# State-space scan as one stream over batches, with the product with C split between GpSimd and VectorE

### What does this kernel compute?

```python
dt = soft_clamp(softplus(x @ Wdt.T + bdt), 0.001, 0.1, 0.5)
B_param, C_param = x @ WB.T, x @ WC.T
A = -exp(soft_clamp(A_log, -5.0, 5.0, 0.5))
dA = exp(soft_clamp(dt[..., None] * A[None, None], -8.0, 8.0, 0.5))
dB = dt[..., None] * B_param[:, :, None, :]
def step(h, inp):
    dAt, dBt, xt, Ct = inp
    h = dAt * h + dBt * xt[..., None]
    h_norm = sqrt(sum(h * h, axis=(1, 2), keepdims=True))
    h = h * minimum(20.0 / (h_norm + 1e-08), 1.0)
    y = einsum('bdn,bn->bd', h, Ct) + Dp * xt
    return (h, y)
```

### What was edited?

The loop over batches is gone: 64 rows run as one unrolled stream, so that the next batch's rows follow at once, and the reduction of the norm and the copy of `y` come one row into the next batch. The product with C is cut at column 512: ScalarE copies and GpSimd multiplies columns 0 to 511, VectorE multiplies columns 512 to 1023 straight from PSUM, with a new semaphore `hd_done`. TensorE takes up the next row of C after both, and B one row earlier than before.

```diff
-                with pe.Fori(0, B) as b:
...
-                    def outputs_row(n):
-                        pe.wait_ge(c_copied, N_ST * b + n)
...
-                    inputs_row(0)
-                    outputs_row(0)
-                    inputs_row(1)
-                    for n in range(N_ST):
-                        if n + 2 < N_ST:
-                            inputs_row(n + 2)
-                        if n + 1 < N_ST:
-                            outputs_row(n + 1)
-                        if n >= 2:
-                            sum_y(n - 2)
-                        if n:
-                            norm(n - 1)
-                    for n in range(N_ST - 2, N_ST):
-                        sum_y(n)
-                    norm(N_ST - 1)
...
+            NS = B * N_ST
+            PC = 512
+            flat = lambda a: a.rearrange("p c t -> p (c t)")
+            two = lambda a: a.rearrange("p (c t) -> p c t", c=CPB)
+            last = lambda i: i % N_ST == N_ST - 1
+
+
+                def broadcast(row, i, bank, full):
+                    b, n = divmod(i, N_ST)
+                    for c in range(CPB):
+                        ins = pe.matmul(psum[:, bank + c, :], sel[0:96, row + n, :],
+                                        bc[0:96, b * S + c * CH:b * S + (c + 1) * CH], start=True, stop=True)
+                    ins.then_inc(full, 1)
+
+                def inputs_row(i):
+                    if i:
+                        pe.wait_ge(u_done, i)
+                    broadcast(0, i, 0, bb_full)
+
+                def outputs_row(i):
+                    if i:
+                        pe.wait_ge(c_copied, i)
+                        pe.wait_ge(hd_done, i)
+                    broadcast(N_ST, i, 2, cb_full)
+
+                def norm(i):
+                    b, n = divmod(i, N_ST)
+                    if b and n == 0:
+                        pe.wait_ge(norm_read, b)
+                    pe.wait_ge(sq_ready, i + 1)
+                    for c in range(CPB):
+                        ins = pe.matmul(psum[0:1, 4 + c, :], ones_b[:, :], sq[:, i % 2, c * CH:(c + 1) * CH],
+                                        start=n == 0, stop=last(i))
+                    ins.then_inc(sq_used, 1)
+
+                def sum_y(i):
+                    b, n = divmod(i, N_ST)
+                    if b and n == 0:
+                        pe.wait_ge(y_added, b)
+                    pe.wait_ge(hc_done, i + 1)
+                    pe.wait_ge(hd_done, i + 1)
+                    for c in range(CPB):
+                        ins = pe.matmul(psum[:, 6 + c, :], ident[:, :], hc[:, i % 2, c * CH:(c + 1) * CH],
+                                        start=n == 0, stop=last(i))
+                    ins.then_inc(hc_used, 1)
+
+                inputs_row(0)
+                outputs_row(0)
+                inputs_row(1)
+                inputs_row(2)
+                for i in range(NS):
+                    if i + 1 < NS:
+                        outputs_row(i + 1)
+                    if i + 3 < NS:
+                        inputs_row(i + 3)
+                    if i:
+                        norm(i - 1)
+                    sum_y(i)
+                norm(NS - 1)
+                link = Chain(act, t_link)
+
+                def decay_a(i):
+                    b, n = divmod(i, N_ST)
+                    if i >= 2:
+                        act.wait_ge(scan_done, i - 1)
+                    link(act.activation(d_a[:, i % 2, :], dt[:, b * S:(b + 1) * S], ACT.Tanh, scale=a16_f[:, n:n + 1]))
+
+                def decay_b(i):
+                    act.activation(d_a[:, i % 2, :], d_a[:, i % 2, :], ACT.Exp, scale=16.0).then_inc(da_ready, 1)
+
+                def copy_c(i):
+                    act.wait_ge(cb_full, i + 1)
+                    if i >= 2:
+                        act.wait_ge(hc_done, i - 1)
+                    act.activation(c_sb[:, i % 2, 0:PC], flat(psum[:, 2:4, :])[:, 0:PC], ACT.Copy).then_inc(c_copied, 1)
+
+                def squares(i):
+                    act.wait_ge(scan_done, i + 1)
+                    if i >= 2:
+                        act.wait_ge(sq_used, i - 1)
+                    act.activation(sq[:, i % 2, :], h_st[:, i % 2, :], ACT.Square).then_inc(sq_ready, 1)
+
+                def take_y(b):
+                    act.activation(two(y_t[:, b * S:(b + 1) * S]), psum[:, 6:8, :], ACT.Copy).then_inc(y_added, 1)
+
+                decay_a(0)
+                decay_b(0)
+                for i in range(1, NS):
+                    decay_a(i)
+                    copy_c(i - 1)
+                    decay_b(i)
+                    if i > N_ST and i % N_ST == 1:
+                        take_y(i // N_ST - 1)
+                    squares(i - 1)
+                copy_c(NS - 1)
+                squares(NS - 1)
+                take_y(B - 1)
+
+                def inputs(i):
+                    b = i // N_ST
+                    dve.wait_ge(bb_full, i + 1)
+                    if i >= 2:
+                        dve.wait_ge(scan_done, i - 1)
+                    dve.tensor_tensor(two(u_in[:, i % 2, :]), psum[:, 0:2, :], two(dtx[:, b * S:(b + 1) * S]), ALU.mult)\
+                       .then_inc(u_done, 1)
+
+                def scan(i):
+                    dve.wait_ge(u_done, i + 1)
+                    dve.wait_ge(da_ready, i + 1)
+                    if i >= 2:
+                        dve.wait_ge(sq_ready, i - 1)
+                        dve.wait_ge(hc_done, i - 1)
+                    dve.tensor_tensor_scan(h_st[:, i % 2, :], d_a[:, i % 2, :], u_in[:, i % 2, :], 0.0,
+                                           ALU.mult, ALU.add).then_inc(scan_done, 1)
+
+                def read_norm(b):
+                    dve.tensor_reduce(small[0:1, 14, b:b + 1], psum[0:1, 4:6, :], AX.XY, ALU.max).then_inc(norm_read, 1)
+
+                def outputs(i):
+                    dve.wait_ge(scan_done, i + 1)
+                    dve.wait_ge(cb_full, i + 1)
+                    if i >= 2:
+                        dve.wait_ge(hc_used, i - 1)
+                    dve.tensor_tensor(hc[:, i % 2, PC:S], flat(psum[:, 2:4, :])[:, PC:S], h_st[:, i % 2, PC:S], ALU.mult)\
+                       .then_inc(hd_done, 1)
+
+                inputs(0)
+                inputs(1)
+                for i in range(NS):
+                    scan(i)
+                    if i + 2 < NS:
+                        inputs(i + 2)
+                    if i > N_ST and i % N_ST == 1:
+                        read_norm(i // N_ST - 1)
+                    outputs(i)
+                read_norm(B - 1)
+                for i in range(NS):
+                    pool.wait_ge(c_copied, i + 1)
+                    pool.wait_ge(scan_done, i + 1)
+                    if i >= 2:
+                        pool.wait_ge(hc_used, i - 1)
+                    pool.tensor_tensor(hc[:, i % 2, 0:PC], c_sb[:, i % 2, 0:PC], h_st[:, i % 2, 0:PC], ALU.mult)\
+                        .then_inc(hc_done, 1)
```

More of the change, by code:

```diff
@@ L1029, in ssm @@
             sm = (var_ready, stats_ready, h_ready, ht_full, ht_ready)
-            (bb_full, cb_full, u_done, da_ready, scan_done, sq_ready, sq_used, c_copied, hc_done, hc_used, y_added, norm_read,
+            (bb_full, cb_full, u_done, da_ready, scan_done, sq_ready, sq_used, c_copied, hc_done, hc_used, y_added, hd_done, norm_read,
              flag_ready, s_link, t_link, y_ready, yt_full, yt_read) = signals(
-                tag, "bb_full cb_full u_done da_ready scan_done sq_ready sq_used c_copied hc_done hc_used y_added "
+                tag, "bb_full cb_full u_done da_ready scan_done sq_ready sq_used c_copied hc_done hc_used y_added hd_done "
                 "norm_read flag_ready s_link t_link y_ready yt_full yt_read")
@@ L1183, in act_scan @@
+                inputs_row(0)
[11 more added lines that the diff above has]
+                norm(NS - 1)
             def act_scan(act):
-                link = Chain(act, t_link)
@@ L1185, in act_scan @@
                 act.wait_ge(a_done, 1)
                 act.wait_ge(dt_done, 2 * B)
[L1187 to L1206, removed]
-                    act.wait_ge(hc_used, N_ST * (b + 1))
-                    act.activation(seq(y_t, b).rearrange("p (c t) -> p c t", c=CPB), psum[:, 6:8, :], ACT.Copy)\
-                       .then_inc(y_added, 1)
@@ L1211, in dve_scan @@
+                decay_b(0)
[9 more added lines that the diff above has]
+                take_y(B - 1)
             def dve_scan(dve):
-                two = lambda a: a.rearrange("p (c t) -> p c t", c=CPB)
@@ L1214, in dve_scan @@
                 dve.wait_ge(dt_done, 2 * B)
[L1215 to L1235, removed]
-                    dve.wait_ge(sq_used, N_ST * (b + 1))
-                    dve.tensor_reduce(small[0:1, 14, ds(b, 1)], psum[0:1, 4:6, :], AX.XY, ALU.max).then_inc(norm_read, 1)
```

### What does the profiler show before the change?

The page is one execution under the profiler, slowest core; times in us unless marked ns, Lnnn a source line. Parts: engine busy times, 40 slices in busy tenths (PEclk is TensorE's granted clock), DMA queues, the critical chain, the costliest instruction groups (busy, mean ns, idle before and its releaser), DMA issues.

```text
span 3796.2 us, 55528 instructions
## 1 busy us (share of the span) xinstructions
PE 3194.9 (84%) x17784; PEld 1380.6 (36%) x17784; DVE 2570.5 (68%) x5123; ACT 1744.4 (46%) x2260; POOL 408.4 (11%) x327
## 2 busy tenths in 40 slices
PE   4599999899984777558999998999658999999996
PEld 1134434356651222212434434666521222222224
DVE  7677767345556888677777762555678888888843
ACT  1045555623324777311555554332101666666673
POOL 5100000000000455450000000000140000000001
PEclk8589999999996888776999998999865999999997
DMA  3300100000000000021010100000160101111000
GB/s 87 90 17 17 26 21 21 1 1 0 0 4 6 0 0 0 24 75 54 25 24 18 25 9 1 1 0 0 24 147 5 28 18 30 30 30 28 18 5 27
DMA packets 63551, 88.91 MB, mean 23 GB/s; under 512 B 11240, under 2 KB 38376, under 8 KB 62568
## 3 DMA queue, kind: packets, MB, share of 16 engines
q1 hardware_dynamic: 63320, 85.86, 9.2%
HBM read 59.87 MB, written 22.54 MB: 22 GB/s over the span
## 4 chain that ended last, share of the span: by engine, by line
PE 63%; DVE 19%; issue 9%; POOL 5%; ACT 3%; SPq 1%; DMA 1%; DVEq 1%; POOLq 0%; ACTq 0%
PE psum L394 15%; PE psum L461 13%; PE psum L732 11%; PE psum L488 9%; PE psum L721 6%; DVE m_max L526 5%; DVE m_max L528 4%; DVE q_stack L1231 4%; ACT e_t L619 2%; POOL q_stack L1253 1%; PE psum L1163 1%; PE psum L397 1%; PE psum L492 1%; PE psum L427 1%; PE psum L202 1%
## 5 line engine op out<-in xcount | busy, mean ns | idle before, releaser
L619 ACT ACTIVATE e_t<-psum 128x1024 f32<-128x1024 f32 (+3 forms) x1280 | 1104.7, 897 | 709.5 <-PE psum L488 381.7
L394 PE MATMUL psum<-k_stack,q_stack 96*128 96x512 bf16 (+3 forms) x2560 | 883.7, 379 | 180.0 <-DMA k_stack<-k_dram 68.6
L526 DVE TENSOR_REDUCE m_max<-psum 128x1 f32<-128x512 f32 (+3 forms) x1536 | 792.0, 553 | 316.2 <-PE psum L394 174.0
L528 DVE TENSOR_REDUCE m_max<-psum 128x4 f32<-128x512 f32 x1024 | 649.7, 685 | 152.3 <-PE psum L394 142.6
L488 PE MATMUL psum<-q_stack,k_stack 120*128 120x512 bf16 (+4 forms) x2560 | 719.7, 353 | 30.0 <-issue 20.5
L394 PEld LDWEIGHTS psum<-k_stack,q_stack 96*128 96x128 bf16 x2560 | 224.9, 98 | 1017.3 <-DVE m_max L528 452.6
L461 PE MATMUL psum<-e_t,v_unit 128*9 128x512 f32 (+3 forms) x5120 | 592.0, 534 | 1.3 <-ACT e_t L619 0.7
L732 PE MATMUL psum<-h_t,k_stack 128*128 128x512 f32 x1024 | 467.2, 600 | 8.6 <-DVE e_t L820 8.6
L861 ACT ACTIVATE e_t<-psum 128x512 f32<-128x512 f32 x256 | 152.0, 597 | 498.9 <-PE psum L732 498.8
L820 DVE TENSOR_TENSOR e_t<-e_t,psum 128x512 f32<-128x512 f32 x256 | 175.1, 687 | 290.2 <-ACT e_t L861 288.6
L488 PEld LDWEIGHTS psum<-q_stack,k_stack 97*128 97x128 bf16 (+1 forms) x2560 | 242.8, 99 | 233.5 <-ACT e_t L619 72.7
(11 more groups left out here) (164 smaller groups left out, 2646.3 us busy)
## 6 DMA issues: line engine op xcount, KB each, us to landing
q_stack<-q_dram SPq DMA_DIRECT2D x144, 192.0 KB
q_dram<-q_parts SPq DMA_DIRECT2D x120, 128.0 KB, 2.3
k_stack<-k_dram SPq DMA_DIRECT2D x48, 192.0 KB
k_stack<-k_dram SPq DMA_DIRECT2D x96, 48.0 KB
k_stack<-in_w SPq DMA_DIRECT2D x2, 2048.0 KB, 14.1
k_dram<-k_parts SPq DMA_DIRECT2D x24, 128.0 KB
q_stack<-m_t SPq DMA_DIRECT2D x64, 48.0 KB
q_stack<-in_zero_rows SPq DMA_DIRECT2D x3, 768.0 KB
```

What stands on the lines that cost most here:

```text
L394: ins = pe.matmul(psum[:, n % 2, 0:w], q_stack[0:SROWS, head, qt * P:(qt + 1) * P], k_stack[0:SROWS, g if causal else head, c * CH:c * CH ...
L526: ins = dve.tensor_reduce(m_max[:, qt, s, c:c + 1], psum[:, n % 2, 0:w], AX.X, ALU.max)
L528: ins = dve.tensor_reduce(m_max[:, qt, s, 4 * c:4 * c + 4], psum[:, n % 2, :].rearrange("p (j k) -> p j k", k=P), AX.X, ALU.max)
L619: act.activation(e_t[:, k % 2, 2 * p:2 * p + 2, off:CH], psum[:, 3 + 2 * p:5 + 2 * p, off:CH], ACT.Exp).then_inc(e_ready, 1)
```

### How long did it take before?

| | before |
|---|---|
| median of 3 runs | 3791.73 us (3790.78 to 3796.89) |
| profiled execution, its own time | 3797.92 us |
| its span in the profile | 3796.2 us |
| mean granted TensorE clock | 0.901 |
| TensorE busy | 3194.9 us (84%) |
| VectorE busy | 2570.5 us (68%) |
| ScalarE busy | 1744.4 us (46%) |
| GpSimd busy | 408.4 us (11%) |
| scans, line 1231 | 64, 205.9 us, mean 3222 ns |
| product with C, line 1253 | 64, 172.2 us, mean 2697 ns |

### What was predicted before the run?

VectorE, nearest to full, was to set the pace: 63 rows x 4.2 = 265 us, plus about 9 for low clock and 4 for norm reductions, 278 in place of 323, so 45 less: 3747 us, range 3733 to 3768.

### Faster or slower?

Faster: a run takes 1.6% less time than it did.

The changed kernel takes 3731.58 us (median of 4 runs, 3731.03 to 3733.20) against 3791.61 us before (4 runs, 3790.78 to 3796.89): 60.0 us less. The ratio of the mean times is 0.9839, with a 95% interval from 0.9823 to 0.9854. The two profiled executions, 3797.92 and 3731.92 us, are 66.0 us apart, because the old kernel's was 6 us above its median; every figure read from the old trace belongs to that longer execution.

What follows compares the result with a forecast made beforehand.

Steps and rivals of the forecast that it cites:

- this of the scan: In each state row, scan and GpSimd product take turns; with the half product the scan falls from 3.43 to 2.28 us.
- a product from PSUM is not held up: In each state row, VectorE's product from PSUM keeps its 1.23 us while GpSimd's product runs.
- row in the steady rhythm, 63 times: VectorE's row of 2.28 + 1.23 + 0.65 = 4.16 us, with a gap 4.2; 63 rows make 265 us.
- low clock at the start: At the stretch's start TensorE needs some 6.4 us a row while its clock is low, adding about 9 us.
- norm reductions among the rows: The norm's reductions, within the stretch of rows, add 4 us.
- last row, with no next product with B: The stretch's end; the forecast had no term for it and took 63 rows at 4.2 us.
- from last scan to last reduction: The tail behind the last scan; the forecast's sum had no term for it.
- TensorE and ScalarE stayed below VectorE's pace: Per row, TensorE needs 3.2 us at full clock and ScalarE 3.7 us, both under 4.2 us.
- the clock held at 1.00 through the former batch ends: Without pauses at batch ends the granted clock, which fell to 0.67 there before, should hold.
- the rest of the span stayed the same: The stages outside the changed stretch do the same work as before.

Runs made afterwards that it cites:

- the second comparison: The three follow-up kernels run on one chip beside the unchanged old kernel, whose median there was 3795.43 us (7 runs, 3788.71 to 3797.29).

### Why was the prediction right about the cause and too high in time?

**The main cause.** The kernel became 60.0 us faster mostly because VectorE's recurrence scan is no longer held up by GpSimd. Before, GpSimd's product of 1024 columns (2.36 us) began with VectorE's product from PSUM (1.23 us) and outlasted it; the scan behind it then took 3.43 us in place of 2.28. The half product, 1.28 us, is over before the scan comes, 1.74 us after the same start. With the stream over batches kept and GpSimd's full product put back, the kernel took 3766.03 us, 34.5 us more than the changed kernel's 3731.58, and its scan 3.40 us. The other part is the ends of batches: with the split kept and the ends put back it took 3746.04 us, 14.5 us more. (By itself the stream took 0.9931 of the old kernel's time, the split 0.9879, both 0.9839.) And with one more GpSimd multiply of 512 columns in each row, for which nothing waits, the changed kernel took 3772.41 us and its scans 2.95: GpSimd's running time alone, with no dependence, lengthens the scan. The forecast said this of the scan, and that a product from PSUM is not held up; that step was right.

The Trainium skill says so too, in "SBUF — State Buffer", section "Who interferes with whom": a VectorE instruction with two SBUF inputs contends with a GpSimd instruction that reads SBUF, and the one that starts second waits until the first has finished with the ports that they share. The traces agree, in both orders, but for 0.1 to 0.2 us: the scan went from 2.28 to 3.43 us where it came second, and GpSimd's product from 2.36 to 4.23 where it did. The same section says that a VectorE instruction with at most one SBUF input, outside the modes that use both ports, is free of it; the products with an operand in PSUM agree, with 1.23 and 0.68 us beside GpSimd.

**The size of the saving.** The forecast saved 45 us from the first scan to the last, and nothing after it. Measured from the first scan to the last norm reduction, the stage went from 333.9 to 269.4 us, 64.5 less. (By the medians the kernel saved 60.0 us; the old kernel's profiled execution was one of its longer ones, 6 us above the median, and where it spent those is open.) The terms:

| term | forecast | measured | forecast saved too little by |
|---|---|---|---|
| row in the steady rhythm, 63 times | 4.2 us | 4.125 us | 4.7 us |
| low clock at the start | 9 us | 0.4 us | 8.6 us |
| norm reductions among the rows | 4 us | 3 x 1.13 us | 0.6 us |
| last row, with no next product with B | not counted | 1.2 us less | 1.2 us |
| from last scan to last reduction | not counted | 10.6 to 6.9 us | 3.7 us |

**The step that failed** is the 9 us for the low clock at the start, which cost 0.4 us. The forecast said that TensorE would need some 6.4 us a row while its clock was low, and took those rows as the pace; 9 us are about four rows, each 2.2 us over its 4.2. That is TensorE's work for a full row; at the start it did not owe one. It issued only broadcasts until the first product with C was there, its norm and sum matmuls came in one by one, and by then the granted clock had gone from 0.50 (1.2 GHz) to 1.00 (2.4 GHz), 10.6 us after the first scan's start. TensorE fell behind for one stretch, busy 10.00 of 10 us between 1230 and 1240, VectorE waited 0.56 us for it once, and at 2.4 GHz it caught up with rows of 3.3 us. The timeline of TensorE in the changed kernel shows it, with VectorE's one wait: one sum at half clock (3.62 us), norm matmuls 3.3 us apart, and then the first idle time again:

```profile
1229.65 1.86 PE L1144 MATMUL psum<-k_stack 96*128 96x512 bf16 x4 [3.18 <-DVE q_stack L1266]
1231.31 3.62 PE L1176 MATMUL psum<-q_stack,ident 128*128 128x512 f32 x4
1234.72 1.63 PE L1144 MATMUL psum<-k_stack 96*128 96x512 bf16 x4
1236.28 0.59 PE L1165 MATMUL psum<-k_stack,ones_b 128*1 128x512 bf16 x2
1236.38 1.22 DVE L1245 TENSOR_TENSOR q_stack<-psum,v_all 128x1024 f32<-128x1024 f32 x1 [0.56 <-PE psum L1144]
...
1239.58 0.59 PE L1165 MATMUL psum<-k_stack,ones_b 128*1 128x512 bf16 x2
1240.10 1.98 PE L1176 MATMUL psum<-q_stack,ident 128*128 128x512 f32 x4
1242.48 1.02 PE L1144 MATMUL psum<-k_stack 96*128 96x512 bf16 x4 [0.39 <-DVE q_stack L1266]
```

A slow engine sets the pace only when the work queued for it exceeds the slack ahead of it; here the slow spell ended first. With 0.4 in place of 9 the same sum gives 3738 us, and the smaller terms of the table, read from the profiled executions, more than cover the rest of the way to 3731.58.

The row was mis-sized by its gaps. Behind each of the two products the next instruction starts some 0.09 us before the recorded end (1.23 us long, the next 1.14 after it), and behind the scan 0.11 us after it, so that 2.28 + 1.23 + 0.68 = 4.19 us come to 4.13. The tail was left out of the sum: after the last scan the old kernel still had two full GpSimd products to do, the first of them held up by that scan, and TensorE, idle meanwhile, took 6.14 us for the last two sums at the first end, mostly at half clock (a single sum takes 1.88 at full clock):

```profile
1301.36 6.14 PE L1163 MATMUL psum<-q_stack,ident 128*128 128x512 f32 x8 [2.64 <-POOL q_stack L1253]
```

These five terms come to 18.8 us; with the 45 forecast that is 64 of the 64.5 measured. The 0.4 of the first scans is what the other terms leave of the 262.5 us; VectorE's one long step there was 4.58 us in place of 4.12.

The parts do not add up. By the stage, the stream alone saves 333.9 - 302.6 = 31.3 us and the split alone 50.4, 81.7 together, where both at once save 64.5, 17.2 less. Most of this lies at the three inner ends of batches. From the last scan of one batch to the first of the next they took 15.5, 15.9 and 16.0 us before and 11.1 each with the split alone. These 14.1 us each part can take only once, for the stream alone has no such ends. The other 3.1 us are not broken down.

Nor was the low clock quite free in the old kernel. Seven times there, each time after a stretch of half clock, TensorE's sums of `y` ran late (one took 3.58 us in place of 1.88). GpSimd's product then started just behind a scan in place of ahead of it, the next scan waited some 0.95 us for a product and took 4.33 us, and two steps of 4.67 us became one of 4.55 and one of 5.57. In all this comes to some 5 us of the old 333.9. The changed kernel has no such row.

Elsewhere the forecast held: TensorE and ScalarE stayed below VectorE's pace, the clock held at 1.00 through the former batch ends but for 3 us behind the third, which cost VectorE nothing, and the rest of the span stayed the same, 3796.2 - 333.9 = 3462.3 us before and 3730.1 - 269.4 = 3460.7 after.

### What carries over to other kernels?

When two engines seem to overlap, compare the duration of one and the same instruction in rows with and without the other's running: a scan of 2.28 or 3.43 us says that they take turns. Then give the second engine only as much as fits under the first one's instructions that are not held up (here 1.28 us under two products from PSUM that last 1.74 us together), even if the first engine has to do the rest itself. Before charging for a spell of low clock, ask what work the slow engine already owes at that point; before summing by rows, count also the tail behind the last one.

### What did the runs show of the hardware?

The scan's delay follows one rule in these traces. It is the time by which the GpSimd multiply outlasts the scan's start, less 0.12 to 0.14 us: 1.28 us gave 1.15 and 2.18 gave 2.05 (before), 1.25 gave 1.12 (stream alone), 0.80 gave 0.67 (added multiply), 0.77 gave 0.64 (the last scan of the changed kernel). Three scans that it outlasted by 0.11 us, in the kernel with the stream alone, took 2.27 us: no delay. In the other order the product waits: in this pair from the kernel before, GpSimd's multiply started 0.19 us after the scan and took 4.23 us in place of 2.36, 1.87 more, the scan's remaining 2.09 less 0.2:

```profile
1429.68 2.28 DVE L1231 TENSOR_TENSOR_SCAN q_stack<-q_stack 128x1024 f32<-128x1024 f32 x1
1429.87 4.23 POOL L1253 TENSOR_TENSOR q_stack<-k_stack,q_stack 128x1024 f32<-128x1024 f32 x1 [3.58 <-PE psum L1163]
```

The old kernel's time also varied more, from 3788.71 to 3797.29 us in the second comparison, than the changed one's, 3731.03 to 3733.20. The three shortest of those seven runs (3788.71 to 3789.53) had a mean granted clock of 0.904 to 0.905, the four longest (3795.43 to 3797.29) one of 0.901 to 0.903. Which stretch this comes from is open.
